# Two attention layers on eight cores: the second mask loaded later and judged in parts, a longer warm-up, and two jobs changed round

### Which function is being tuned?

```python
# layer zero: latents = x (256 x 256), context = ctx_2048 (1601 x 256), 16 heads of 16
h = concatenate([ctx, x]); q = x @ q_w + q_b; k, v = split(h @ kv_w + kv_b)
attn = softmax(where(concatenate([mask_BxS2_ik0, ones]), q @ k.T / 16, -inf))   # 1857 keys
r = rmsnorm(attn @ v @ out_w + out_b + x) * postnorm_w
x1 = gelu(r @ mlp_w1 + mlp_b1) @ mlp_w2 + mlp_b2 + x
# layer one: grouped attention of x1 over the 1601 context rows, 32 query heads, 8 key heads of 8
scores = (x1 @ Wq + bq) @ (ctx @ Wk + bk).T / sqrt(8) + mask_Bx1xSxS2_ff0      # 256 x 1601, all zeros here
y = layernorm(softmax(scores) @ (ctx @ Wv + bv) @ Wo + bo + x1) * gamma + beta
```

### What was edited?

The second mask no longer lies on the MLP's tiles but on the first layer's projection weights and keys, and is loaded once the last job of layer zero has filled its scores. It is judged in eight parts of 401 columns, folded into the first part, and the verdict's steps stand between layer one's steps on GpSimd. The MLP no longer waits for it. The warm-up at the start has 29 matmuls, not 11. The last job of layer zero comes behind the first of layer one, and rings are counted by a job's rank in its layer. The first mask's tail is loaded before the weights. All orders and the assignment of PSUM banks are new (only the start of one is shown).

```diff
+PUT_AT = (4, 5, 6, 8)
...
-T_RING = 8
-WARM = 11
-JUDGE_STEPS = 1 + 5 + 13 + 3
-JOBS = [(0, G, h) for h in range(QB) for G in range(L0.NG)] + [(1, G, h) for h in range(QB) for G in range(L1.NG)]
+WARM = 29
+MASK_PARTS, MASK_COLS = 8, 401
+JUDGE_STEPS = 2 * MASK_PARTS + 1 + 4 + 9 + 3
+JOBS = [(0, G, 0) for G in range(L0.NG)] + [(1, G, 0) for G in range(L1.NG)] + [(1, G, 1) for G in range(L1.NG)]
+for at, G in zip(PUT_AT, range(L0.NG)):
+    JOBS.insert(at, (0, G, 1))
...
 POOL_ORDER = (
-    "CCKIJJFFIFFJJFFFFFFFIFFFFFI")
+    "CCIJJFFFIKFKKKKKKKKFJJFFFFFFFFFFIFI")
...
         hT = sb("hT", [P, HALVES, HT], F32)
-        w_qk0 = sb("w_qk0", [P, HALVES, 2 * H], F32)
+        with ExitStack() as early:
+            w_qk0 = sb("w_qk0", [P, HALVES, 2 * H], F32, early)
+            keys0 = sb("keys0", [P, L0.NG, KEYS0], F32, early)
+        mask_place = sb("mask_place", [P, HALVES * 2 * H + L0.NG * KEYS0], F32)
+        mask1 = mask_place[:, 0:QB * SC]
...
-        with ExitStack() as early:
-            mask1 = sb("mask1", [P, QB, SC], F32, early)
         cubic = sb("cubic", [P, 2, 512], F32)
         hidden = sb("hidden", [P, F], F32)
...
-                    if kind == "judge":
-                        pool.wait_ge(in_skip, 16)
-                        pool.tensor_copy(skip_f[:], mask_skip[:]).then_inc(judge_step, 1)
-                        steps = 1
-                        for row, n in ((skip_f, S_FIRST // 100), (mask1[:].rearrange("p b k -> p (b k)"), QB * SC)):
-                            if n > S_FIRST:
-                                pool.wait_ge(in_mask1, 32)
-                            pool.wait_ge(judge_step, steps)
-                            pool.tensor_scalar(row[:, 0:n], row[:, 0:n], 0.0, None, ALU.is_equal).then_inc(judge_step, 1)
-                            steps += 1
+                    if kind == "judge" and a[0] < MASK_PARTS:
+                        part = mask1[:, a[0] * MASK_COLS:min((a[0] + 1) * MASK_COLS, QB * SC)]
+                        if a[0] == 0:
+                            pool.wait_ge(in_mask1, 32)
+                            pool.wait_ge(in_skip, 16)
+                            pool.tensor_copy(skip_f[:], mask_skip[:]).then_inc(judge_step, 1)
+                            pool.tensor_scalar(part, part, 0.0, None, ALU.is_equal).then_inc(judge_step, 1)
+                        else:
+                            pool.tensor_scalar(part, part, 0.0, None, ALU.is_equal).then_inc(judge_step, 1)
+                            pool.wait_ge(judge_step, 2 * a[0] + 1)
+                            pool.tensor_tensor(mask1[:, 0:part.shape[1]], mask1[:, 0:part.shape[1]], part, ALU.mult).then_inc(judge_step, 1)
+                    if kind == "judge" and a[0] == MASK_PARTS:
...
+                        for row, n in ((skip_f, S_FIRST // 100), (mask1, MASK_COLS)):
                             while n > 1:
...
                 sp.dma_start(columns[:], t["columns"]).then_inc(in_x, 16)
+                sp.dma_start(mask_tail[:], t["mask0"][:, S_FIRST:SC]).then_inc(in_mask, 16)
                 sp.dma_start(w_qk0[:], halves(t["w_qk0"])).then_inc(in_w, 16)
                 sp.dma_start(x_T, halves(t["xT"][0])).then_inc(in_x, 16)
                 sp.dma_start(hT[:, :, S_FIRST:SC], ctx_T[:, :, S_FIRST:SC]).then_inc(in_tail, 16)
-                sp.dma_start(mask_tail[:], t["mask0"][:, S_FIRST:SC]).then_inc(in_mask, 16)
...
                 sp.dma_start(w_2[:], halves(t["w_2"])).then_inc(in_w2, 16)
+                sp.dma_start(w_o[1][:], halves(t["w_o1"])).then_inc(in_o1, 16)
+                sp.wait_ge(full["k0"], 2 * L0.NG)
+                sp.wait_ge(full["fill"], ACT_NTH["fill", OF_RANK[0][-1], 1, 3])
                 for i in range(QB):
-                    sp.dma_start(mask1[:, i], t["mask1"][0, i * P:(i + 1) * P]).then_inc(in_mask1, 16)
-                sp.dma_start(w_o[1][:], halves(t["w_o1"])).then_inc(in_o1, 16)
+                    sp.dma_start(mask1[:, i * SC:(i + 1) * SC], t["mask1"][0, i * P:(i + 1) * P]).then_inc(in_mask1, 16)
...
                     if kind == "up":
                         k = 2 * a[0] + a[1]
-                        if k == 0:
-                            act.wait_ge(judge_step, JUDGE_STEPS)
```

More of the change, by code:

```diff
@@ L73 @@
 M_RING = 4
-T_RING = 8
-WARM = 11
-JUDGE_STEPS = 1 + 5 + 13 + 3
-JOBS = [(0, G, h) for h in range(QB) for G in range(L0.NG)] + [(1, G, h) for h in range(QB) for G in range(L1.NG)]
-NJOBS, N0 = len(JOBS), QB * L0.NG
+WARM = 29
[4 more added lines that the diff above has]
+    JOBS.insert(at, (0, G, 1))
+NJOBS = len(JOBS)
+OF_RANK = [[n for n in range(NJOBS) if JOBS[n][0] == layer] for layer in range(2)]
+RANK = [OF_RANK[JOBS[n][0]].index(n) for n in range(NJOBS)]
+FIRST1 = OF_RANK[1][0]
 BANKS_OF = (4, 2)
@@ L85 @@
 PRODS = {0: 2, 1: 7}
-NORMS = [(0, 2 * m, 2 * m + 2) for m in range(4)] + [(1, N0 + 4 * m, N0 + 4 * m + 4) for m in range(4)]
+NORMS = [(0, OF_RANK[0][2 * m:2 * m + 2]) for m in range(4)] + [(1, OF_RANK[1][4 * m:4 * m + 4]) for m in range(4)]
+T_SLOT = [RANK[n] % 4 if JOBS[n][0] == 0 else 4 + RANK[n] % 8 for n in range(NJOBS)]
 TAIL_ROWS = SC - 12 * P
@@ L114 @@
     "A": [("k0", G) for G in range(4)], "C": [("k1", c) for c in range(2)], "E": by_bank(JOB_LANES["scan"]),
-    "F": [x for n in range(NJOBS) for x in [("max", n)] + ([("place", n)] if n < N0 else [])],
+    "F": [x for n in range(NJOBS) for x in [("max", n)] + ([("place", n)] if JOBS[n][0] == 0 else [])],
     "I": [x for m in range(len(NORMS)) for x in [("norm", m)] + ([("stats", m % 4 // 2), ("scale", m % 4 // 2)] if m in (5, 7) else [])],
@@ L120 @@
     "A": [(kind, G) for G in range(4) for kind in ("q0", "k0")], "B": [("v0", b) for b in range(3)], "C": [("k1", c) for c in range(2)],
-    "D": [("v1", c) for c in range(4)], "F": [("place", n) for n in range(N0, NJOBS)], "G": by_bank(JOB_LANES["fill"]),
+    "D": [("v1", c) for c in range(4)], "F": [("place", n) for n in OF_RANK[1]], "G": by_bank(JOB_LANES["fill"]),
     "H": [("read", n) for n in range(NJOBS)],
@@ L125 @@
 POOL_LANES = {
-    "C": [("k1", c) for c in range(2)], "F": [("split", n) for n in range(N0, NJOBS)], "I": [("rms", 0), ("rms", 1), ("std", 0), ("std", 1)],
-    "J": [x for h in range(QB) for x in (("q1", h), ("x1", h))], "K": [("judge",)]}
+    "C": [("k1", c) for c in range(2)], "F": [("split", n) for n in OF_RANK[1]], "I": [("rms", 0), ("rms", 1), ("std", 0), ("std", 1)],
+    "J": [x for h in range(QB) for x in (("q1", h), ("x1", h))], "K": [("judge", i) for i in range(MASK_PARTS + 1)]}
 def banks_of(step):
@@ L156 @@
 PE_ORDER = (
[L157 to L160, removed]
+    "AAAEAEAECEFCGAFGAEAEBGFBEBGHEHGHGFHGIHIGHEHHEIDIEFIGDJGJJEDDJFEJEHHGFJJJJGEHGEHGIEHIEEEHEEEFGEGEHFGEHGEHGEHGEHGEHGEHEFEEHGEGEEHEGEIHGEHFGIHE"
@@ L161 @@
+    "GIEGEHHJGEHGEGJEGEHFJGEHHHGEHGEJGEGJEGEHGFEHHGEJJJJGEGHEKHGEHGEGHGEHEGHEFGHEGEHGHEGIEGHEGFIHEGEHGHEGHEGHEGEHGEGHEFGHEGHEGHEGHEGHEGEHFGEHGEHG"
+    "EHGEHGHEGEHGEGHEFHGEGHEGHEGHEHGEHGEGHEFHHGEGHEGHEGHGEHEGEHFGEHGEHGEHGEHGEHGEHGEGHEFHGEGHEHHHGEGHEHHGEGFHEGHEGHEGHEIGHEGHEGIHEGEHGFEGHEGHEGHG"
+    "IGGGHEIHEHIGGGHFGHHHGGHHHHHHHGGHHGHGHGHHHIII")
 DVE_ORDER = (
-    "AEEEEAEEEEFCFEEEECAEEEEFEEEEAFEEEEFFEEEEEIEEEFFEEEEEEEEIEEEFEEFEEEFJFKEEEEJJJJEEEEFJFEJEEEEEEEFFEEEEEEEEIEEEEEEFEEEEEEEEEEEEEEEEFIEEEEEEEEEJ"
@@ L163 @@
-    "EEEEFEEEEJEJEEJJEEEEEEFJEEEEEEEEEEJEEEEEEEEFEEEEEEEEEEEEEEEEEEFEEEEEEFEEEEEEEEEEEEIEEFEEEEEEEEEEEEEEFEEEEEEEEEEEEEEEFEEEEEEEEEEEEEFEEEEIEEEE"
-    "EEIEEEEEEEFEEEEEEIEEEEEEFEEEEEEEEEEEEEFEEEEEEEEEEEEEEFEEIEEEEEEEEEEEEFIII")
+    "AEEEEAEEEEFEEEECFEEEECFAFEEEEAEEEEFFEEEEEEEEFFIEEEEEIEEEFEFEEEJJEEJJEJEFJFEEEEJEEEEFFEEEEIEEEEEEEEEEEFEEEEEEEEFEFEEEEEEEEEEEEFEEEEEEEEEEEEEE"
+    "EIFEEEEEEEEJEEEEEEEFEJEEEEJJEJEEEEJEEFEJEEEEEEEEEEEEEKFEEEEEEEEEEEEEEFIEEEEEEEEEEEEEEEFEEEEEEEEEEEEEFEEEEEEEEEEEEEEEFEEEEEEEEEEEEEEFEEEEEEEE"
@@ L165 @@
+    "EEEEEFEEEEEEEEEEEEEEEFEEEEEEEEEEEEEFEEEEEEEEEEIEEEEFEEEEEEEEEEIIEIEEEFIII")
 ACT_ORDER = (
-    "AAAAACBGGGGCGGGGAAABBGGGGGGHGGHDGGGIGDGGGGGGGGHGGGGDHDIIGGJGGJJJGJGGGGGGGJHGGGGJJJJGGGGHGGGGIHGGGGFGGGGGGHGGGGFGGIGGIGGGGGJGGGFGGJGGHGGJGGGG"
-    "GGJJHFGGJGGGGGGGGGGGGGGGGJGHGFJGGGJGGGJGGGGGGGGGGGGFHGGGGGGFGGGGGGGGGHGGGGGIFGGGGGGGGGGHGGGGGGFGGGGGGGGHGGGGGFGGGGGGGHGGGGGGFGGGGIGGGGGGHGGG"
-    "GGGGGFGGGGGGHGGGGGGFGGGGGGGGHGGGGGGGGGGGGFGGHGGGGFGGIGGGGGGGHGGGGGGFGGGGGHGGGGGGGGGHGGGGGGGGGHI")
+    "AAAAACCGGGGAGGGAGABGGGGBBGGGGHGGGGGGGHGGGGGIGGHGGHDIIGGGGDJGGGGJJJJDDJHGGGGJJJJGGGGGGGHGGGGGIHFGGGGGGGGGGGGGGGGHGFGGGGGGGHGGGGFGIGGGIGGJGGGG"
@@ L169 @@
+    "GGJGHGFJJGGJGGGGGGGGJGGGFGHGGJJJJGGGGGGGGGGGGGGFGHGGGGGGGGGGIFGGGGGGHGGGGGGGGGFGGGGGGGHGGGGGFGGGGGGGGGGHGGGGGGFGGGGGGGGHGGGGGGFGGGGGGHGGGGGG"
+    "FGGGGGGGGGGHGGGGGGFGGGGHGGGGGGGGGGGFGGHGGGGGGIGGGGGGGFGGGHGGGGGGGGGIGGGFGGHGGGGGGGHGGGGGGGGGGHI")
 POOL_ORDER = (
-    "CCKIJJFFIFFJJFFFFFFFIFFFFFI")
+    "CCIJJFFFIKFKKKKKKKKFJJFFFFFFFFFFIFI")
 BANKS = (
-    "01234560213456012345601623450162345016324506132456013245610324561023456140235621430562143056214305621430536214053462105213046521360542136054"
@@ L173 @@
```

(96 more changed lines are left out.)

### Where does the old version spend its time?

The page is one execution under the profiler, slowest core; times in us unless marked ns, Lnnn a source line. Parts: engine busy times, 40 slices in busy tenths (PEclk is TensorE's granted clock), DMA queues, the critical chain, the costliest instruction groups (busy, mean ns, idle before and its releaser), DMA issues.

```text
span 286.0 us, 9474 instructions; the slowest of 8 cores (277.9 to 286.0 us)
## 1 busy us (share of the span) xinstructions
PE 262.9 (92%) x4009; PEld 155.6 (54%) x4009; DVE 179.8 (63%) x367; ACT 168.7 (59%) x379; POOL 52.8 (18%) x116
## 2 busy tenths in 40 slices
PE   6699999749999999989999999999999999999950
PEld 2135456738476787544576656555545555556630
DVE  6136363300463435997857899999999999994020
ACT  2013616324013526454875599999998889989920
POOL 3489400004981003000100030100000100000000
PEclk9689999955555999995999999999999999999997
DMA  6970249993000000000000000000000000000000
GB/s 125 284 263 6 46 131 179 165 295 127 0 0 2 0 2 2 2 2 2 1 2 3 2 2 2 3 2 2 2 3 3 2 21 2 3 2 5 2 3 26
DMA packets 5298, 12.39 MB, mean 43 GB/s; under 512 B 657, under 2 KB 3998, under 8 KB 5154
## 3 DMA queue, kind: packets, MB, share of 16 engines
q1 hardware_dynamic: 5250, 11.73, 16.2%
HBM read 10.22 MB, written 1.49 MB: 41 GB/s over the span
## 4 chain that ended last, share of the span: by engine, by line
PE 64%; DMA 11%; POOL 7%; SPq 4%; DVE 4%; ACT 4%; issue 3%; POOLq 0%; ACTq 0%; DVEq 0%
PE s_psum L2009 19%; PE s_psum L1984 11%; PE s_psum L1944 10%; DMA s_mask<-in_mask 7%; PE s_psum L2056 3%; ACT s_probs L2141 3%; POOL s_mask L1756 3%; DMA s_hT<-in_ctxT 3%; POOL s_mask L1751 3%; DVE s_m_parts L2214 3%; PE s_psum L2069 3%; PE s_psum L1974 2%; PE s_psum L1931 2%; PE s_psum L1890 2%; PE s_psum L2091 2%
## 5 line engine op out<-in xcount | busy, mean ns | idle before, releaser
L2141 ACT ACTIVATE s_probs<-s_psum 128x512 f32<-128x512 f32 (+2 forms) x288 | 138.7, 556 | 32.0 <-PE s_psum L1974 23.3
L2214 DVE TENSOR_REDUCE s_m_parts<-s_psum 128x1 f32<-128x512 f32 x192 | 118.9, 681 | 10.1 <-PE s_psum L1944 9.3
L2009 PE MATMUL s_psum<-s_probs,s_values 128*9 128x128 f32 (+2 forms) x2048 | 80.6, 284 | 0.5 <-ACT s_probs L2141 0.4
L2009 PEld LDWEIGHTS s_psum<-s_probs,s_values 128*9 128x9 f32 (+2 forms) x2048 | 46.7, 94 | 26.3 <-issue 15.3
L2208 DVE TENSOR_REDUCE s_m_parts<-s_psum 128x1 f32<-128x330 f32 x64 | 27.9, 492 | 39.0 <-PE s_psum L1931 39.0
L1984 PE MATMUL s_psum<-s_queries,s_keys 50*128 50x256 bf16 (+1 forms) x416 | 44.6, 276 | 0.5 <-ACT s_probs L2141 0.2
L1944 PE MATMUL s_psum<-s_keys,s_queries 50*128 50x512 bf16 (+1 forms) x256 | 43.3, 343 | 0.2
L1984 PEld LDWEIGHTS s_psum<-s_queries,s_keys 50*128 50x128 bf16 (+1 forms) x416 | 17.8, 96 | 18.9 <-issue 4.4
L1715 POOL CAST s_m_pieces<-s_minus_m 128x4 bf16<-128x4 f32 x16 | 3.2, 200 | 117.2 <-DVE s_minus_m L2227 117.2
L1974 PE MATMUL s_psum<-s_queries,s_keys 18*110 18x128 f32 x384 | 19.3, 317 | 5.8 <-issue 5.5
L1944 PEld LDWEIGHTS s_psum<-s_keys,s_queries 50*128 50x128 bf16 x256 | 12.8, 94 | 17.5 <-issue 7.7
(11 more groups left out here) (127 smaller groups left out, 231.9 us busy)
## 6 DMA issues: line engine op xcount, KB each, us to landing
s_keys<-s_kp SPq DMA_DIRECT2D x2, 802.0 KB, 11.3
s_mask<-in_mask SPq DMA_DIRECT2D x2, 800.5 KB, 20.6
s_w_1q<-in_w_1q SPq DMA_DIRECT2D x1, 1280.0 KB, 15.1
s_hT<-in_ctxT SPq DMA_DIRECT2D x1, 1200.0 KB, 10.8
s_w<-in_w SPq DMA_DIRECT2D x1, 1024.0 KB, 19.6
s_keys<-s_kp SPq DMA_DIRECT2D x2, 401.0 KB, 14.7
s_kp<-s_pc_k SPq DMA_DIRECT2D x2, 300.8 KB, 4.6
s_w_qk<-in_w_qk SPq DMA_DIRECT2D x1, 512.0 KB, 5.7
```

The lines of the kernel that those rows point to most:

```text
L2009: last = mm(out_ps[32 * j:32 * j + d], v, probs[0:k, unit % NPROB, c0:c0 + P], start=(kb == 0), stop=(kb == (NB0, L1.NKB)[JOBS[n][0]] - 1))
L2141: nc.scalar.activation(probs[0:k, unit % NPROB, 0:cols], bank(step[:3], i)[0:k, 0:cols], ACT.Exp, scale=SCALE[(L0, L1)[JOBS[n][0]]]).then_ ...
L2214: dve.tensor_reduce(m_parts1[:, n % M_RING, i, jj, c:c + 1], ps, AX.X, ALU.max).then_inc(scanned, 1)
```

### How long did it take before?

| | us |
|---|---|
| median of 3 runs | 289.98 (289.48 to 291.07) |
| the profiled execution's own time | 287.83 |
| its span, slowest core (core 3) | 286.0; cores from 277.9 to 286.0 |
| TensorE matmul busy | 262.9 (92%) |
| VectorE busy | 179.8 (63%) |
| ScalarE busy | 168.7 (59%) |
| GpSimd busy | 52.8 (18%) |

### Did it help?

Run time went up by 2.3%.

The changed kernel took 296.57 us, the median of 4 runs (294.82 to 298.08), against 289.73 for the kernel before beside it: 1.0234 times the time, with a 95% interval of 1.016 to 1.0308. The forecast was 278 us.

A forecast was written before the change was run, and what follows sets the result against it. TensorE was taken to bound the kernel wherever fed, at half speed from 57 to 93 us. Gains of 8 (clock), 2 (idle), 2 (warm-up) and 0 (jobs), together 12 off 290.0, gave 278 us, range 268 to 288.

The forecast's parts named there:

- GpSimd has little to do there: Under layer one's attention: the second mask's verdict, put there in parts, fits on GpSimd; no loss was counted.
- a case of 293 us on the other side: Mask's load under layer one stops TensorE 5.5 us, low clock costs about 9 us, first stop stays; slower had chance 0.09.
- With the mask's load gone the stop shrinks and the clock returns: From 57 to 93 us: moving the load shrinks or ends TensorE's stop, so full clock returns earlier; 8 us gained.
- 2 us of idle: From 57 to 93 us: of TensorE's 4.8 us of idle, 2 us were counted as gain.
- the clock's term: From 57 to 93 us: 31.2 us busy at full clock would give 15.6 us back; half, 8 us, counted.
- The low clock behind a stop: From 57 to 93 us: the low level, 1.2 GHz, granted clock 0.50, began behind TensorE's stop of 5.55 us.
- A warm-up until the data are there saves 2 us: At the start: warm-up lasting until data arrive keeps the clock for the first key projection, saving some 2 us.
- The exchange of two jobs: 0: Where layers zero and one meet: changing two jobs round leaves every engine's work as it is; 0 us.

### Why was the prediction wrong?

The forecast was 278 us, from 290.0 less 12, with a range of 268 to 288; the time was 296.6, 2.3% above the kernel before. Two steps make up nearly all of the 18.6 us between: 10 us of gain that did not come, and 6 to 8 us of loss that had been counted at nothing.

**Main cause of the measured outcome.** The verdict on the second mask, now under layer one, held back a step that TensorE waits for. GpSimd takes its steps in order. It worked on the verdict from 154.4 to 175.5 us without a break, and the split of the fifth job's maximum, whose input was ready at 168.2 us, ran at 175.4. TensorE stood for 5.2 us and then worked for 8 us at a mean granted clock of 0.68, in sum 7.8 us by this estimate. With that split and the two short steps behind it put ahead of the verdict's last two steps the kernel took 288.9 us, 1.0013 times the kernel before, where the change had 1.0234. In the section "Step-by-step: what each phase is for" of the Trainium skill's page "TensorE: Matmul & The Clock Gate" TensorE is named as the only engine that reorders; the trace agrees, since GpSimd left a step that was ready waiting for 7.2 us behind steps that stood ahead of it in its list.

**"GpSimd has little to do there", the step that failed.** The share of busy time was read and not the order. A verdict of 21 us in one run fits into an engine that is 18% busy, but not between two splits whose inputs came 10 to 14 us apart there. The prediction counted nothing for it. With the mask's move alone and the verdict spread over four gaps between splits the kernel took 288.07 us, and TensorE's wait for a split was 0.6 us on the slowest core. The prediction named a case of 293 us on the other side, near the measured time by luck: its mechanism was another, that the mask's load would stop TensorE's instructions, and the load moved from 141 to 147 us and no such stop came. Its sum was wrong too: it put 14.5 us on 278 though the first stop was to stay, which would also take away the 10 us counted for it and give 302.5.

**"With the mask's load gone the stop shrinks and the clock returns", counted at 8 us, and 2 us of idle: failed.** TensorE stopped inside a group of matmuls near 56 us, for 5.55 us on the slowest core, and ran at 0.50 of the clock until 93 us. The load stood beside this in time and was taken for its cause. With the mask moved and all else as before the kernel took 288.07 us, 0.9977 times the time (0.9932 to 1.0021): the stop lasted 5.7 us and the clock was 0.50 as before. The chain of waits had put 20.2 us of load and 8.3 us of comparison on the path; TensorE had other queued work under them, 31.2 of 36.0 us busy, and freeing the MLP of them gave nothing. What holds the stop is the load of layer one's keys, 2.4 MB: with it and the 1.28 MB of weights queued behind it issued later the changed kernel took 278.9 us, and the stretch from 57 to 93 us ran at 0.95; with only those weights issued later it took 296.45 us. While the keys moved, no transfer of instructions came on the changed kernel's slowest core, and TensorE started again 3.1 us after the next one was seen (last section). So the stop and its low clock were worth more than was counted, 16 to 18 us in the changed kernel, where the stop was longer, but the change did not remove them. The size of the clock's term was rough as well: half of the low-clock time was to come back, but the same 24 score matmuls took 1.63 us at the low level and 0.92 at the high one, which is 44%, so a matmul here takes 1.8 times as long at the low clock and not twice.

**The low clock behind a stop: held.** Behind every such stop, 3.06 to 9.36 us long in six kernels, the granted clock of the next 2 us was 0.50 (once 0.53), its low level (1.2 GHz). The low clock lasted very differently: on two cores of one execution of the changed kernel, both with stops above 7 us, the stretch from 57 to 93 us had 0.51 and 0.71. The Trainium skill's page "TensorE: Matmul & The Clock Gate" says in "What's actually happening" that the default state is throttled and activity releases it; the trace agrees in that the clock fell after idleness and came back under work, though two cores worked at the low level without a pause from 59 to 91 us (busy 32.0 and 31.9 of 32 us at 0.51 and 0.50).

**"A warm-up until the data are there saves 2 us": half of it.** The first key projection fell from 2.40 to 1.30 us, and the projection of layer one's keys began 1.06 us earlier, at 22.03 for 23.09 on the slowest cores. But the lead did not reach the end: TensorE stopped earlier, at 51.1 us for 55.7, and for longer, 5.99 to 8.00 us for 3.1 to 5.6. With 11 warm-up matmuls the changed kernel took 294.34 us, not distinguishable from 296.6.

**"The exchange of two jobs: 0": held in sum with the warm-up, not shown by itself.** The kernel with the new orders, the long warm-up and the split moved ahead took 288.9 us; the kernel with the old order and the mask's move alone 288.07. What the new orders and the long warm-up bring and cost comes to less than 1 us in sum; one by one they were not tried.

### What carries over to other kernels?

Before long work is put on an engine that is mostly idle, look at the gaps between the steps that others wait for, not at its share: the longest piece must fit into the gap, and the pieces must be spread over several. A transfer that stands beside a stop in time, and even on the chain, is not yet its cause: a stop inside a group of equal matmuls that the trace puts down to "issue" was moved only by moving one certain load, and it was worth more than all the rest of the change. Count the engine's instructions up to such a stop; if the count is the same in two kernels, look at when the instructions' own transfers came and not only at the data.

### What did the runs show of the hardware that was not expected?

TensorE stopped behind the same number of matmuls in different kernels: 591 in the kernel before, with the mask's move alone, and with the changed order and 11 warm-up matmuls; 592 in the changed kernel, with the split ahead, and with the weights later. The 29 or 11 matmuls of the warm-up count among them, so 18 more brought the stop 17 matmuls earlier in the work. With the keys' load moved, TensorE passed this place without a pause, and a stop of 2.21 us came on its slowest core behind 840.

The instructions themselves came late, and the traces show it: they list the transfers of instructions in queues of their own, most of them in the queue `q8` in packets of some 16 KB (34 packets with 0.56 MB in the whole run). The changed kernel's slowest core from 38.5 to 54 us (two rows) and from 55.5 to 57.5 us, then the slowest core of the kernel with the keys later, from 37 to 52 us:

```profile
DMA packets 144, 2.46 MB, mean 159 GB/s; under 512 B 48, under 2 KB 48, under 8 KB 48
q1 hardware_dynamic: 144, 2.46, 99.0%
...
q8 instruction: 1, 0.02, 4.8%
...
q8 instruction: 2, 0.03, 0.8%
```

While the keys moved no instruction packet came on the changed kernel's core; the next was under way at 56 us, 18.5 us behind the last, and TensorE started again at 59.08. With the keys later, packets came at 45.5 and 50.5 us. In steps of half a microsecond the same holds for all eight cores of each kernel. In the six kernels with the stop, the last packet before TensorE's new start came 16 to 20.5 us behind the one before it, and the start followed 3.1 to 4.1 us behind its step; with the keys later, the first packet after 40 us came 9 to 10.5 us behind the one before it. The trace does not say which engine's instructions a packet holds. The keys do not hold the queues by many small packets: their 2.46 MB went in 96 packets of some 26 KB and 48 small ones. The 1.28 MB of weights went in packets of 1 KB (1213 packets, 1.21 MB from 54 to 60 us), and they did not make the stop.

The cores of one execution differ in the stop by up to 4 us (5.5 to 9.4 us with the split ahead), and most of all in how long the low clock lasts behind it, which no run here explains.
